# Cluster logits moved to TensorE and ScalarE, four slots of turned probabilities, first loads on two queues, and all written orders replaced

## The chip, the cores and the metric

The kernel runs on one core of a Trainium2 chip. The metric is the device time of one execution in microseconds (us). The engines are PE (TensorE, matrix products and transposes), DVE (VectorE), ACT (ScalarE), POOL (GpSimd) and SP (SyncE, which here only issues transfers). Each has its own in-order queue; they meet at semaphores.

## The reference, cut to what matters

The input is x, 8 batches of 512 rows of 256 values. Four layers follow one another, each added to x after a layer norm: cluster attention, a mixture of experts, landmark attention, and the same mixture of experts again.

```
x_r    = x.reshape(B, 64, 8, C)                      # 64 clusters of 8 rows
logits = einsum('bctd,cd->bct', x_r, w_assign)       # row . its own cluster's vector
w      = softmax(logits, axis=-1)                    # over the 8 rows of a cluster
ck, cv = weighted sums of k and v over each cluster
y      = softmax([scores with earlier ck, scores with own group's k]) @ [cv, v]
```

The mixture of experts sends each row to the one expert of eight with the highest router probability. Landmark attention inverts a 64x64 kernel per head with six iterations of matrix products. Everything is fp32.

## The kernel before, in words

x stays in SBUF in the tile X from the first load to the last store. The work is two blocks. In the first (`cluster_attention`) the eight batches 0 to 7 go through cluster attention, and the experts of batches 0 to 3 (group m0) run among batches 4 to 7. In the second (`landmark_attention`) the batches go through landmark attention, with the other expert groups (m1, m2, m3, and d7, the last batch, dense) among them. A group's tokens are routed (`ln`, `rn`, `rx`, `lg`, `lt`, `c1` to `s4`), scattered to DRAM by expert (`sc`, POOL, L274), loaded (`ld`, SP), turned and multiplied (`tt`, `ty`), stored (`st`) and gathered back (`ga`, `co`).

A batch of cluster attention is a prelude and 16 units. The prelude: `xn` (normalised rows, DVE L759, with L754 and the layer norm where statistics are due), `xT0`, `xT1` (turned on PE L947, brought out by ACT L885), the cluster logits, `q0 q1 k0 k1` (PE L958; DVE L800 and L808 bring them out; ACT L880 copies the keys), `xb`, `xbT`, `ckv` (weighted rows and the clusters' k and v), `v0`, `v1`. The cluster logits are four DVE instructions (`lg`, L767: xn times the row's cluster vector, summed to one value per row); PE turns the 128x4 result to 4x128 (`lgT`, L950); DVE takes maxima and subtracts (L774, L776); ACT takes the exponential (`lexp`, L888); DVE sums, inverts and multiplies (`lsum`, L783 to L787); PE turns the weights back (`wT`, L963), and DVE spreads them over the clusters of a tile with the table own16 (L793).

A unit u is four heads of 128 query rows: `score` (PE L1001, four units at once), `mask` (DVE L839), `max` (DVE L845), `shift` (POOL L727), `exp` (ACT L913), `turn` (PE L1010, brought out by ACT L919 to one of two slots of pT), `weigh` (PE L1023, 64 small products). `norm` (DVE L853, L855) divides, `yT` and `pj` project (PE L1031, L1037), and DVE adds to X (L864).

PE's results go through a ring of seven PSUM banks (`Ring`), claimed in the order of PE's entries; a claim waits until the bank's last user has emptied it. What each engine does and when is not computed in the kernel: the tables CLUSTER_ORDER and LANDMARK_ORDER hold one written list per engine, whose entries are `batch.item` or `group.item`, and each engine walks its own list. In LANDMARK_ORDER the entries R i.g and N i.g are the two products of iteration i for head group g on PE (L1520 and L1533); DVE and POOL work lies between them.

All first loads are issued by SP: x of batch 0 in one transfer of 512 KB, 13 tables and weights that share one semaphore, then the rest of x. The first user of any of the 13 (DVE before L767, PE before q0, POOL before L720) waits for all of them. POOL's L720 adds the projection's bias to a batch of X.

Of the kernel before, what the change touches and what calls it, by code (L numbers as in the profile page):

```python
# [7 lines left out]
ALU = mybir.AluOpType  # L8
# [575 lines left out]
def cluster_attention(nc, X, stats, ident, norm, w, experts, qkv, targets):  # L584

    with ExitStack() as ctx:
# [19 lines left out]
        wassign = sb("wassign", [P, NT, C])  # L606
# [4 lines left out]
        own16 = sb("own16", [P, 32])  # L611
# [5 lines left out]
        dump = sb("dump", [P, C])  # L617
        logit = sb("logit", [P, NT])
        lrow = sb("lrow", [NT, T // NT])
        lmax = sb("lmax", [NT, 16])  # L620
        lexp = sb("lexp", [NT, T // NT])
        lsum = sb("lsum", [NT, 16])
# [10 lines left out]
        pT = sb("pT", [P, 2, HQ, P])  # L633
# [9 lines left out]
        s_x = [sem(f"x_loaded{b}") for b in range(B)]  # L643
        s_ident = sem("identity")
        s_const = sem("const_loaded")
# [5 lines left out]
        s_logit = sem("logit_ready")  # L651
        s_lexp = sem("logit_exp")
        s_lsum = sem("cluster_softmax_steps")
        s_lw = sem("cluster_weights")
# [14 lines left out]
        LOADS = 16 * 13  # L669
# [29 lines left out]
        def _(pool):  # L699
# [38 lines left out]
        def _(dve):  # L738
# [4 lines left out]
            def body(item, n, par):  # L743
# [1239 lines left out]
```

## Time and profile before

| | us |
|---|---|
| median of 3 runs | 1219.05 |
| lowest, highest | 1217.95, 1221.56 |
| the profiled execution | 1219.83 |
| its span (first to last instruction) | 1217.9 |

| engine | busy us | share of the span |
|---|---|---|
| PE, products | 1017.4 | 84% |
| PE, weight loads | 727.8 | 60% |
| DVE | 805.8 | 66% |
| ACT | 623.0 | 51% |
| POOL | 481.5 | 40% |

The busy time of an engine is the union of its instructions. The shares are averages over stages with different limits. The last rows of cluster attention are added to X at 468 us; the landmark stage follows. In the rows below, a line such as L767 is that line of the kernel; "<-" after a bracket names what ended the idle time before the instruction.

### The profile page before, as it was taken

Reading aid. Unit: us, or ns where it says so; the run is one execution under the profiler, and the core shown is the slowest. Engines: PE = TensorE matmul, PEld = TensorE weight load, DVE = VectorE, ACT = ScalarE, POOL = GpSimd, SP = SyncE. Lnnn points to the kernel's source line nnn. Section 1 sums busy time; section 2 is a strip of 40 time slices with the busy share of each in tenths; the row PEclk is TensorE's granted clock in tenths of the full one; section 3 lists DMA queues with packets and bytes.
Section 4 is the critical chain, followed back from the end, with each engine's and each line's share of the span. In section 5 each row is a group of like instructions: output and inputs, shape, how many; then the busy total and the mean of one; then the engine's idle time right before and its main releaser. Section 6 shows DMA issues by size and latency. Waiting matters only on the chain. (4 is left out here: it accounts for less than half of the span.)

```text
span 1217.9 us, 37321 instructions
## 1 busy us (share of the span) xinstructions
PE 1017.4 (84%) x15173; PEld 727.8 (60%) x15173; DVE 805.8 (66%) x2036; ACT 623.0 (51%) x1371; POOL 481.5 (40%) x491
## 2 busy tenths in 40 slices
PE   4789888777999876887899988687899998776988
PEld 2566565544767654556666676555676776555653
DVE  4898889744868885677655565855653766564636
ACT  1456554542655544646555565245565575253640
POOL 2234434234334661058431346601642346415612
PEclk9899899867999997999999999688899988887998
DMA  9600000002212110002011101100131100102423
GB/s 316 222 3 2 2 3 2 2 10 88 71 55 62 29 33 16 2 31 68 11 53 29 57 12 45 48 1 19 45 109 33 45 15 19 44 18 97 130 83 105
DMA packets 51320, 62.08 MB, mean 51 GB/s; under 512 B 5712, under 2 KB 46416, under 8 KB 51152
## 3 DMA queue, kind: packets, MB, share of 16 engines
q1 hardware_dynamic: 45392, 43.94, 11.3%
q0 software_dynamic: 5760, 15.74, 4.1%
q8 instruction: 125, 2.05, 0.7%
q14 instruction: 43, 0.35, 0.1%
HBM read 30.04 MB, written 29.62 MB: 49 GB/s over the span
## 5 line engine op out<-in xcount | busy, mean ns | idle before, releaser
L727 POOL TENSOR_TENSOR a_pr<-a_pr,a_smax 128x512 f32<-128x512 f32 x128 | 133.2, 1041 | 241.5 <-DVE a_smax L845 232.1
L1185 POOL TENSOR_TENSOR b_tm<-b_aw,b_sq 128x320 f32<-128x320 f32 (+1 forms) x96 | 74.1, 775 | 151.4 <-ACT b_sq L1401 142.5
L1165 POOL TENSOR_TENSOR b_pa<-b_pa,b_amax 128x512 f32<-128x512 f32 x64 | 67.6, 1057 | 105.6 <-ACT b_pa L1373 100.6
L913 ACT ACTIVATE a_pr<-a_pr 128x512 f32<-128x512 f32 x128 | 78.3, 630 | 60.3 <-POOL a_pr L727 60.0
L919 ACT ACTIVATE a_pT<-a_bank 128x512 f32<-128x512 f32 x128 | 72.4, 595 | 64.2 <-PE a_bank L1023 32.5
L274 POOL DMA_INDIRECT rows_sorted<-f_rows,f_pos x60 | 58.7, 979 | 104.1 <-DVE f_pos L365 85.1
L839 DVE TENSOR_TENSOR a_pr<-a_bank,a_mask 128x512 f32<-128x512 f32 x128 | 82.9, 683 | 20.0 <-PE a_bank L1001 14.9
L1520 PE MATMUL b_bank<-b_aw 64*64 64x80 f32 x1536 | 78.1, 243 | 19.6 <-DVE b_aw L1304 17.5
L1010 PE MATMUL a_bank<-ident,a_pr 128*128 128x128 f32 x512 | 77.7, 291 | 16.7 <-ACT a_pr L913 15.8
L1533 PE MATMUL b_bank<-b_uq,b_sq 64*64 64x80 f32 (+1 forms) x1536 | 74.5, 236 | 18.0 <-DVE b_uq L1295 17.0
L1520 PEld LDWEIGHTS b_bank<-b_aw 64*64 64x64 f32 x1536 | 64.5, 141 | 40.4 <-issue 39.5
L1533 PEld LDWEIGHTS b_bank<-b_uq,b_sq 64*64 64x64 f32 x1536 | 62.3, 139 | 36.6 <-issue 35.7
L285 POOL DMA_INDIRECT f_rows<-results_sorted,f_pos x60 | 57.8, 964 | 65.7 <-issue 33.1
L845 DVE TENSOR_REDUCE a_smax<-a_pr 128x4 f32<-128x512 f32 x128 | 82.3, 676 | 0.3
L1174 POOL TENSOR_TENSOR b_pa<-b_pa,b_asum 128x512 f32<-128x512 f32 x64 | 67.4, 1053 | 31.9 <-DVE b_asum L1287 27.7
L1010 PEld LDWEIGHTS a_bank<-ident,a_pr 128*128 128x128 f32 x512 | 61.1, 148 | 31.2 <-issue 26.9
L1023 PE MATMUL a_bank<-a_V,a_pT 128*32 128x17 f32 x4096 | 59.1, 189 | 24.3 <-issue 14.0
L1295 DVE SCALAR_TENSOR_TENSOR b_uq<-b_aw,b_bank 128x320 f32<-128x320 f32 (+1 forms) x96 | 41.7, 435 | 56.5 <-ACT b_sq L1401 55.8
L1023 PEld LDWEIGHTS a_bank<-a_V,a_pT 128*32 128x32 f32 x4096 | 48.5, 114 | 49.5 <-issue 41.5
L1304 DVE SCALAR_TENSOR_TENSOR b_aw<-b_tm,b_bank 128x320 f32<-128x320 f32 (+1 forms) x96 | 42.0, 437 | 51.1 <-PE b_bank L1533 37.1
L552 PE MATMUL b_bank<-experts_w,f_xgT 128*128 x260 | 69.3, 397 | 1.5 <-ACT f_xgT L470 0.6
L958 PE MATMUL a_bank<-a_xT,a_wqkT 128*128 128x512 f32 x128 | 66.1, 656 | 1.2 <-ACT a_pT L919 0.8
(224 smaller groups left out, 2367.4 us busy)
## 6 DMA issues: line engine op xcount, KB each, us to landing
f_xg<-rows_sorted SPq DMA_DIRECT2D x42, 256.0 KB, 2.9
results_sorted<-f_yg SPq DMA_DIRECT2D x42, 256.0 KB, 2.4
rows_sorted<-f_yg SPq DMA_DIRECT2D x2, 2944.0 KB, 17.9
X<-in_x SPq DMA_DIRECT2D x8, 512.0 KB, 8.3
out<-X SPq DMA_DIRECT2D x7, 512.0 KB
experts_w<-in_e_wT SPq DMA_DIRECT2D x2, 1024.0 KB, 9.6
rows_sorted<-f_rows,f_pos POOLq DMA_INDIRECT x60
f_rows<-results_sorted,f_pos POOLq DMA_INDIRECT x60
```

Source lines behind the costliest of these rows:

```text
L552: last = mm(gb[:, 0:C], self.xgT[:, k % 3, kc, :], ew[:, kc, bass.ds(e, 1), :], start=(kc == 0), stop=(kc == 1))
L727: nc.gpsimd.tensor_tensor(out=pr[:, u % AHEAD], in0=pr[:, u % AHEAD], in1=smax[:, u % AHEAD, :].unsqueeze(2).broadcast_to([P, HQ, KEYS]), ...
L839: pre.emptied(V_.tensor_tensor(out=pr[:, u % AHEAD], in0=gb[:].rearrange("p (h k) -> p h k", h=HQ), in1=mask[:, u // 4, :].unsqueeze(1).br ...
L845: V_.tensor_reduce(out=smax[:, u % AHEAD, :], in_=pr[:, u % AHEAD], axis=AX.X, op=ALU.max)\
L913: nc.scalar.activation(pr[:, u % AHEAD], pr[:, u % AHEAD], ACT.Exp, scale=float(HD) ** -0.5)\
L919: pre.emptied(nc.scalar.activation(pT[:, u % 2], gb[:].rearrange("p (h q) -> p h q", h=HQ), ACT.Copy), n, item)
L1010: last = nc.tensor.transpose(gb[:, h * P:(h + 1) * P], pr[:, u % AHEAD, h, :], ident[:])
L1023: last = mm(O[32 * j:32 * j + 32, hd * DV:(hd + 1) * DV], pT[:, u % 2, h, 32 * j:32 * j + 32], V[j // 2][:, par, t, hd, :], start=True, st ...
L1165: nc.gpsimd.tensor_tensor(out=p, in0=p, in1=amax[:, (n * NA + u) % AHEAD].unsqueeze(2).broadcast_to([P, H8, M]), op=ALU.subtract).then_inc ...
L1185: nc.gpsimd.tensor_tensor(out=tm[:, a:b, k], in0=aw3[:, a:b, k], in1=sq[:, a:b, k], op=ALU.subtract).then_inc(s_tm, 1)
L1520: last = mm(I[gr][r, (s - a) * AW:(s - a + 1) * AW], aw[r, par, s, 0:M], aw[r, par, s, :], start=True, stop=True)
L1533: last = mm(I[gr][r, c], sq[r, s, 0:M], uq[r, s, k], start=True, stop=True)
```

## The change

The cluster logits are computed in another way. PE multiplies all clusters' vectors of a tile with xT (`lc`: eight products of 32x128 results, as the router's), so the result is 128 rows (32 per tile, of which 16 are clusters) by 128 tokens. DVE adds a table that is 0 where the token belongs to the cluster and -1e30 elsewhere, and takes the negated maximum; ACT takes the exponential with that as its bias and the sum as its second output; PE turns the 128x128 weights (`wT`), ACT brings them out, and the division is put into the copy of `xb` as a scale (`cinv`, one reciprocal on DVE). `lg`, `lgT` and DVE's `wT` are gone.

pT has four slots instead of two: `turn` of unit u waits for `weigh` of unit u-4 instead of u-2.

The first loads: x of batch 0 comes in two halves of 256 KB with a semaphore each; SP issues these, the q and k weights, the v weights and the projection's; ACT issues ten transfers (cluster vectors, ownc, bqk, tabq, tabk, parity, bv, tabc, mask, bp) ahead of its other work. Each group has its own semaphore, and each first user waits for its group alone.

All lists of CLUSTER_ORDER and LANDMARK_ORDER are replaced. The landmark stage has the same entries in another order.

```diff
-        pT = sb("pT", [P, 2, HQ, P])
+        TURNED = 4
+        pT = sb("pT", [P, TURNED, HQ, P])
...
-            sp.dma_start(X[:, 0:NT, :], xv[0]).then_inc(s_x[0], 16)
-            for dst, src in loads:
-                sp.dma_start(dst, src).then_inc(s_const, 16)
+            for i in range(2):
+                sp.dma_start(X[:, 2 * i:2 * i + 2, :], xv[0][:, 2 * i:2 * i + 2]).then_inc(s_x0[i], 16)
+            sp.dma_start(wqkT[:], cw[:, 0:2 * C].rearrange("(k p) n -> p k n", p=P)).then_inc(s_wqk, 16)
+            sp.dma_start(wvT[:], cw[:, 2 * C:3 * C].rearrange("(k p) n -> p k n", p=P)).then_inc(s_vw, 16)
+            sp.dma_start(wpT[:], w["a_w_projT"].rearrange("(k p) n -> p k n", p=P)).then_inc(s_late, 16)
...
-            pool.wait_ge(s_const, LOADS)
...
                 elif item == "xn":
 
+                    if n == 0:
+                        pool.wait_ge(s_late, LATE)
...
-                elif item == "lg":
+                elif item == "lc":
+
                     if n == 0:
-                        dve.wait_ge(s_const, LOADS)
-                        dve.wait_ge(s_zero, 1)
-                    for t in range(NT):
-                        dve.wait_ge(s_xn, n * NT + (t + 1))
-                        V_.tensor_tensor_reduce(
-                            out=dump[:], in0=xn[:, t, :], in1=wassign[:, t, :], scale=1.0, scalar=0.0,
-                            op0=ALU.mult, op1=ALU.add, accum_out=logit[:, t:t + 1]).then_inc(s_logit, 1)
-                        dve.wait_ge(s_logit, n * NT + (t + 1))
...
+                        dve.wait_ge(s_wa, WA)
+                    else:
+                        pre.filled_bank(dve, n - 1, "wT")
+                    gb = pre.filled_bank(dve, n, item)
+                    pre.emptied(V_.tensor_tensor(out=clog[:], in0=gb[:, 0:P], in1=ownc[:], op=ALU.add), n, item)
+                    pre.brought_out(dve, n, [item])
+                    V_.tensor_reduce(out=cmax[:], in_=clog[:], axis=AX.X, op=ALU.max, negate=True).then_inc(s_cmax, 1)
                 elif item == "lsum":
 
                     dve.wait_ge(s_lexp, n + 1)
...
+                    V_.reciprocal(cinv[:], csum[:]).then_inc(s_cinv, 1)
...
                 elif item == "lexp":
-                    pre.brought_out(act, n, ["lgT"])
-                    nc.scalar.activation(lexp[:], lrow[:], ACT.Exp).then_inc(s_lexp, 1)
+                    act.wait_ge(s_cmax, n + 1)
+                    nc.scalar.activation(clog[:], clog[:], ACT.Exp, bias=cmax[:], accum_out=csum[:]).then_inc(s_lexp, 1)
+                elif item == "wT":
+                    gb = pre.filled_bank(act, n, item)
+                    pre.emptied(nc.scalar.activation(wsel[:].rearrange("p t c -> p (t c)"), gb[:, 0:P], ACT.Copy),
+                                n, item)
...
-                    wait_later(act, s_pv, n * UNITS + (u - 1))
-                    pre.emptied(nc.scalar.activation(pT[:, u % 2], gb[:].rearrange("p (h q) -> p h q", h=HQ), ACT.Copy),
+                    wait_later(act, s_pv, n * UNITS + (u - TURNED + 1))
+                    pre.emptied(nc.scalar.activation(pT[:, u % TURNED], gb[:].rearrange("p (h q) -> p h q", h=HQ), ACT.Copy),
...
-                elif item == "lgT":
-                    pe.wait_ge(s_logit, (n + 1) * NT)
-                    last = nc.tensor.transpose(gb[0:NT, 0:P], logit[:], ident[:])
+                elif item == "lc":
+
+                    if n == 0:
+                        pe.wait_ge(s_wa, WA)
+                    pre.brought_out(pe, n, ["xT0", "xT1"], item)
+                    for kc in range(2):
+                        for t in range(NT):
+                            last = mm(gb[32 * t:32 * t + 32, 0:P], wassign[:, kc, 32 * t:32 * t + 32],
+                                      xT[:, kc, t * P:(t + 1) * P], start=(kc == 0), stop=(kc == 1))
...
                 elif item == "wT":
-                    pe.wait_ge(s_lw, n + 1)
-                    pe.nop(nofuse=True)
-                    last = nc.tensor.transpose(gb[:, 0:NT], lrow[:], ident[0:NT, 0:NT])
+                    pe.wait_ge(s_lexp, n + 1)
+                    last = nc.tensor.transpose(gb[:, 0:P], clog[:], ident[:])
```

In the orders, the stretch of PE's list in which group m0 is routed goes from

```
-        3.weigh14 3.weigh15 3.pj2 3.yT3 3.pj3 4.v1 4.score0 m0.rx0.0 m0.rx0.1 5.xT0 m0.lg0 m0.rx1.0 m0.rx1.1 m0.lt0
-        4.turn0 m0.lg1 m0.rx2.0 m0.rx2.1 m0.lt1 m0.lg2 m0.lt2 5.xT1 5.lgT 4.weigh0 m0.rx3.0 m0.rx3.1 m0.lg3 m0.lt3
-        4.turn1 4.turn2 4.turn3 m0.s2 4.score4 5.q0 4.weigh1 4.weigh2 5.k0 5.k1 4.weigh3 4.turn4 4.turn5 4.turn6
```

to

```
+        3.weigh13 3.weigh14 3.weigh15 3.pj2 3.yT3 3.pj3 4.turn0 5.xT0 4.turn1 5.xT1 4.turn2 4.turn3 4.score4
+        4.weigh0 5.lc 5.q0 m0.rx0.0 m0.rx0.1 4.weigh1 4.weigh2 m0.lg0 5.k0 m0.lt0 m0.rx1.0 m0.rx1.1 4.turn4 4.weigh3
+        m0.lg1 4.turn5 4.turn6 4.score8 m0.rx2.0 m0.rx2.1 m0.lt1 m0.lg2 4.turn7 5.k1 m0.rx3.0 m0.rx3.1 m0.lt2 m0.lg3
+        4.weigh4 m0.lt3 4.turn8 4.turn9 4.weigh5 4.weigh6 m0.s2 4.weigh7 4.yT0 5.wT 5.q1 5.xb 5.v0 4.turn10 m0.cT
```

and POOL's list there from `4.shift3 m0.sc0 m0.sc1 4.shift4 ... 4.shift7 m0.sc2 ... m0.sc6 4.shift8 m0.sc7 ... m0.sc15 4.shift9` to `4.shift11 m0.sc0 ... m0.sc15 4.shift12`.

## Rows read from the trace of the kernel before

**Rows 1.** The page, busy time (us, share of the span, instructions) of each engine.

```profile
PE 1017.4 (84%) x15173; PEld 727.8 (60%) x15173; DVE 805.8 (66%) x2036; ACT 623.0 (51%) x1371; POOL 481.5 (40%) x491
```

**Rows 2.** Windows: stretch, its length, busy of PE, PEld, DVE, ACT, POOL; clock; DMA share; GB/s.

```profile
0.00:37.00 37.00, 20.18 (x81) 11.18 (x89) 17.02 (x52) 7.16 (x14) 7.36 (x11) 0.95 1.00 328
37.00:230.00 193.00, 162.57 (x3160) 116.09 (x3144) 170.93 (x401) 102.61 (x200) 75.94 (x68) 0.93 0.07 24
230.00:300.00 70.00, 51.47 (x537) 31.81 (x536) 34.35 (x98) 29.45 (x57) 25.36 (x26) 0.68 0.11 38
300.00:467.00 167.00, 148.70 (x2829) 112.57 (x2828) 135.98 (x274) 95.84 (x207) 79.68 (x74) 0.99 0.16 49
467.00:1218.00 751.00, 634.45 (x8581) 456.20 (x8580) 447.50 (x1215) 387.98 (x894) 293.14 (x313) 0.91 0.15 46
```

**Rows 3.** Timeline, 0 to 62 us: start, length, engine, line, operation, count, idle before.

```profile
0.74 0.43 SPq L685 DMA_DIRECT2D X<-in_x  x1
5.37 1.41 DVE L754 BATCH_NORM_STATS2 stats<-X 128x6 f32<-128x256 f32 x4 [5.37 <-DMA X<-in_x]
...
12.66 2.51 POOL L720 TENSOR_TENSOR X<-X,a_bp 128x1024 f32<-128x1024 f32 x1 [6.97 <-DMA a_wassign<-in_a_w_assign]
12.68 0.60 ACT L885 ACTIVATE a_xT<-a_bank 128x512 f32<-128x512 f32 x1 [0.26 <-PE a_bank L947]
...
13.02 2.44 DVE L767 CUSTOM_DVE_ANT_0 a_dump<-a_xn,a_wassign 128x256 f32<-128x256 f32 x1
...
16.46 0.37 PE L950 MATMUL a_bank<-ident,a_logit 128*4 128x128 f32 x1 [3.81 <-DVE a_logit L767]
...
16.67 7.12 PE L958 MATMUL a_bank<-a_xT,a_wqkT 128*128 128x512 f32 x12
...
25.49 0.20 PE L963 MATMUL a_bank<-ident,a_lrow 4*128 4x4 f32 x1 [1.71 <-DVE a_lrow L787]
...
36.53 1.12 PE L1001 MATMUL a_bank<-a_keys,a_qT 32*64 32x256 f32 x32
```

**Rows 4.** DVE by line to 468 us: count, busy us, mean ns, idle before; then L767's min/median/max.

```profile
L767 DVE CUSTOM_DVE_ANT_0 a_dump<-a_xn,a_wassign 128x256 f32<-128x256 f32 x32 | 24.6, 770 | 2.1 <-DMA a_wassign<-in_a_w_assign 1.3
...
L767 DVE DVE_READ_ACCUMULATOR2_ANT a_logit<- 128x1 f32 x32 | 2.6, 80 | 0.0
L793 DVE TENSOR_TENSOR a_wsel<-a_bank,a_own 128x128 f32<-128x128 f32 x8 | 2.3, 285 | 1.6 <-PE a_bank L963 1.6
...
L774 DVE TENSOR_REDUCE a_lmax<-a_bank 4x16 f32<-4x128 f32 x8 | 2.2, 274 | 6.7 <-PE a_bank L950 6.7
...
L767 DVE CUSTOM_DVE_ANT_0 a_dump<-a_xn,a_wassign x32: 408/425/2472, 12.5 to 385.2; 128x256 f32<-128x256 f32 x32
```

**Rows 5.** Groups by line and form, whole span: the nearest kinds to what is added.

```profile
L1272 DVE RECIPROCAL b_esum<-b_esum 128x1 f32<-128x1 f32 x64 | 9.9, 155 | 24.9 <-PE b_bank L1483 24.5
L1237 DVE TENSOR_TENSOR b_k<-b_bank,b_k2max 128x128 f32<-128x128 f32 x32 | 9.3, 292 | 1.1
...
L500 PE MATMUL b_bank<-f_xT,experts_router 128*32 128x128 f32 x192 | 9.1, 313 | 4.6 <-ACT f_xT L443 4.5
...
L500 PE MATMUL a_bank<-f_xT,experts_router 128*32 128x128 f32 x64 | 4.3, 420 | 2.5 <-ACT f_xT L443 2.5
...
L950 PE MATMUL a_bank<-ident,a_logit 128*4 128x128 f32 x8 | 2.5, 315 | 8.2 <-DVE a_logit L767 8.2
```

**Rows 6.** Waits of ACT and DVE to 467 us: line, releaser, total us, times, longest.

```profile
ACT a_pT L919 <- PE a_bank L1023: 32.5, 26, 3.7
...
DVE a_rsum L853 <- remote: 17.3, 3, 12.1
```

**Rows 7.** Timeline of POOL: one of nine scatters in a row, 284.74 to 295.84 us.

```profile
286.03 0.96 POOL L274 DMA_INDIRECT rows_sorted<-f_rows,f_pos  x1 [0.31 <-issue]
```

**Rows 8.** Waits of PE from 467 us on.

```profile
PE b_bank L1520 <- DVE b_aw L1304: 17.5, 20, 1.6
PE b_bank L1533 <- DVE b_uq L1295: 17.0, 16, 6.4
```

More of the change, by code:

```diff
@@ new lines @@
+        0.xT0 0.xT1 0.lc 0.q0 0.k0 0.k1 0.wT 0.q1 0.xb 0.v0 0.xbT 0.ckv 0.v1 0.score0 0.turn0 0.turn1 0.turn2
+        0.turn3 0.weigh0 0.weigh1 0.score4 1.xT0 1.xT1 0.weigh2 0.weigh3 1.lc 1.q0 1.k0 0.turn4 0.turn5 0.turn6
+        0.score8 1.k1 0.turn7 1.wT 1.q1 0.weigh4 0.weigh5 0.weigh6 0.weigh7 0.turn8 0.turn9 0.turn10 0.score12 1.xb
+        0.turn11 0.yT0 1.v0 1.xbT 0.pj0 1.ckv 1.v1 0.weigh8 0.weigh9 0.weigh10 0.weigh11 0.turn12 0.turn13 0.weigh12
+        0.weigh13 0.turn14 0.yT1 0.turn15 0.weigh14 1.score0 0.weigh15 0.pj1 0.yT2 2.xT0 2.xT1 0.pj2 2.lc 2.q0 2.k0
@@ new lines @@
+        1.turn0 1.turn1 1.turn2 1.score4 1.turn3 2.k1 2.wT 1.weigh0 1.weigh1 1.weigh2 1.weigh3 1.turn4 2.q1 0.yT3
+        1.turn5 1.turn6 1.score8 2.xb 1.weigh4 1.turn7 0.pj3 1.yT0 2.v0 1.weigh5 1.weigh6 1.weigh7 1.turn8 1.turn9
+        1.turn10 1.score12 1.turn11 1.weigh8 1.weigh9 1.weigh10 1.weigh11 2.xbT 1.pj0 1.yT1 2.ckv 2.v1 1.turn12
+        1.turn13 1.turn14 2.score0 1.turn15 1.pj1 1.yT2 1.weigh12 1.weigh13 1.weigh14 1.weigh15 1.pj2 3.xT0 3.xT1
+        2.turn0 3.lc 2.turn1 2.turn2 2.score4 2.turn3 3.q0 3.k0 3.k1 2.turn4 2.turn5 2.turn6 2.weigh0 2.weigh1
@@ new lines @@
+        2.weigh2 2.weigh3 2.score8 1.yT3 3.wT 3.q1 2.turn7 3.xb 2.weigh4 2.weigh5 2.weigh6 2.weigh7 3.v0 2.turn8
+        2.turn9 2.turn10 3.xbT 2.score12 2.weigh8 1.pj3 2.turn11 3.ckv 3.v1 2.yT0 2.turn12 2.turn13 2.turn14
+        2.weigh9 2.weigh10 2.weigh11 3.score0 2.pj0 2.yT1 2.turn15 2.weigh12 2.weigh13 2.weigh14 3.turn0 3.turn1
+        3.turn2 3.turn3 3.score4 2.weigh15 2.pj1 2.yT2 2.pj2 4.xT0 4.xT1 3.weigh0 3.weigh1 3.weigh2 3.weigh3 4.lc
+        4.q0 4.k0 3.turn4 3.turn5 3.turn6 2.yT3 3.score8 3.weigh4 3.weigh5 3.weigh6 3.turn7 4.k1 4.wT 4.q1 2.pj3
@@ new lines @@
+        4.weigh4 m0.lt3 4.turn8 4.turn9 4.weigh5 4.weigh6 m0.s2 4.weigh7 4.yT0 5.wT 5.q1 5.xb 5.v0 4.turn10 m0.cT
+        m0.bi0 m0.bi1 4.turn11 4.pj0 5.xbT 5.ckv 4.score12 5.v1 4.yT1 4.pj1 4.weigh8 4.weigh9 4.weigh10 4.weigh11
+        4.turn12 4.turn13 4.yT2 4.turn14 5.score0 4.turn15 4.weigh12 4.weigh13 4.weigh14 4.weigh15 m0.tt0 m0.tt1
+        4.pj2 m0.tt2 m0.ty0 6.xT0 6.xT1 5.turn0 m0.tt3 m0.ty1 m0.ty2 m0.tt4 m0.tt5 5.turn1 5.turn2 m0.ty3 m0.ty4
+        5.turn3 5.score4 5.weigh0 6.lc 5.weigh1 5.weigh2 5.weigh3 4.yT3 m0.tt6 m0.tt7 m0.ty5 6.q0 5.turn4 6.k0 6.k1
@@ new lines @@
+        5.turn5 5.turn6 m0.tt8 5.score8 5.turn7 m0.ty6 m0.ty7 6.wT m0.ty8 6.q1 m0.tt9 5.turn8 m0.tt10 m0.tt11
+        5.weigh4 5.weigh5 5.weigh6 5.weigh7 6.xb 5.turn9 5.turn10 m0.ty9 5.score12 5.turn11 6.v0 6.xbT 4.pj3 m0.tt12
+        5.yT0 6.ckv 6.v1 5.turn12 5.turn13 5.turn14 5.weigh8 5.weigh9 5.weigh10 5.weigh11 6.score0 5.turn15 5.pj0
+        5.yT1 m0.ty10 5.weigh12 5.weigh13 5.weigh14 5.weigh15 m0.tt13 7.xT0 7.xT1 m0.ty11 6.turn0 m0.ty12 m0.ty13
+        6.turn1 6.turn2 6.turn3 5.pj1 5.yT2 6.score4 6.weigh0 6.weigh1 6.weigh2 7.lc 6.weigh3 m0.tt14 m0.tt15 7.q0
@@ new lines @@
+        5.pj2 5.yT3 m0.ty14 m0.tt16 6.turn4 m0.tt17 7.k0 6.turn5 6.turn6 7.k1 6.score8 6.turn7 m0.ty15 m0.ty16 5.pj3
+        m0.tt18 m0.ty17 7.wT 7.q1 m0.tt19 6.yT0 6.turn8 6.turn9 6.turn10 6.weigh4 6.weigh5 6.weigh6 6.weigh7 7.xb
+        6.score12 6.turn11 7.v0 7.xbT m0.tt20 m0.ty18 m0.ty19 7.ckv m0.tt21 m0.tt22 6.turn12 6.turn13 6.turn14
+        7.score0 6.weigh8 6.weigh9 6.weigh10 6.weigh11 6.turn15 m0.ty20 m0.ty21 m0.ty22 6.pj0 7.turn0 7.turn1
+        7.turn2 7.score4 6.weigh12 6.weigh13 6.weigh14 7.turn3 7.v1 6.yT1 6.pj1 6.yT2 6.weigh15 7.turn4 7.turn5
@@ L1928, in _tables @@
     tabc = R[:ncl][:, dims].T[:, None, :] * parity[:, :, None]
-    own16 = (np.arange(P)[:, None] // per == np.arange(32)[None]).astype(np.float32)
+    ownc = np.where(np.arange(P)[None] // per == np.arange(P)[:, None] % 32, 0.0, -1e30)
     row = np.arange(P)
```

642 lines of the change are left out of this document (308 added, 334 removed).

## The prediction

> **What bounds the kernel now.** Start with the busy shares of the page: TensorE (PE) is busy 84% of the span, VectorE (DVE) 66% [rows 1]. No engine is full, so the stages are read one by one [rows 2]. Up to 37 us everything hangs on one chain from the first rows of x to the first score; PE is busy 20.18 of 37 us. From 37 to 230 us (the rest of batch 0 to the last rows of batch 3, with the preludes of batches 1 to 4) DVE is busy 170.93 of 193 us (89%) and PE 162.57 (84%): DVE is the tighter engine and PE stands close behind. From 230 to 300 us the four batches' tokens are routed to experts; DVE is busy 34.35 of 70 us, PE 51.47 at a granted clock of 0.68. From 300 to 467 us PE is busy 148.70 of 167 us (89%) and DVE 135.98 (81%): here PE is the tighter. From 467 us on it is the landmark stage, 751 us, in which the change touches nothing but the order of the entries.
>
> **The first chain.** The first rows of x release DVE at 5.37 us. The cluster logits (L767) then hold everything: the second of batch 0's four takes 2.44 us, because GpSimd adds the bias to X at L720 from 12.66 us for 2.51 us and the two end together. The transposed xT is ready at 13.28 us (12.68 + 0.60), yet PE can turn the logits only at 16.46 us, and q0, queued behind it on PE, starts at 16.67 us. PE later stands 1.71 us before the weights' transpose (25.49 us), for DVE's last softmax step. The first score starts at 36.53 us [rows 3].
>
> In the new kernel the logits are PE work on xT (lc), so they can start at 13.3 us where their bias has landed. Eight matmuls of this shape (two instructions each, 16 in all) took 4.3/4 = 1.08 us in the cluster stage and 9.1/12 = 0.76 us later [rows 5]; with the clock still low I take 1.08. So q0 starts near 14.4 instead of 16.67 us: 2.3 us. The wait of 1.71 us before wT goes too, since wT now needs the exponential alone, which is four DVE and ScalarE (ACT) steps of 0.3 us behind lc, long done when k1 is multiplied (its 7.12 us of q0, k0, k1 stay). What is late next is the ACT queue: wT is now brought out behind both pairs of k's copies. That eats little or nothing of it, but the bounds are 1 us (only part of the first gain) and 8 us (the scores' masks and maxima also overlap as the new order alternates them). I take **4 us**. Splitting x's first load lets two of four statistics start before 5.37 us; the last two still wait for all 512 KB, so I count it at nothing (a loss of 0.5 us or a gain of 0.5 us is possible). The ten loads now issued by ACT take its queue 0.43 us each by the issue of x's first rows [rows 3], 4.3 us; ACT has nothing to do before 11.8 us, which hides them. In these 37 us the DMA engines are full already (share 1.00, 328 GB/s) [rows 2]: two queues can change which bytes come first, not how fast they come.
>
> The Trainium skill, on its page "DMA: Bandwidth & Descriptors", section "Issuing engines are not separate DMA queues", says that DMAs started by different engines run on the same 16 DMA engines and interleave, and that several issuers save only the time of issuing. By that rule the second queue is worth nothing, and loads from ACT may even slip between the two halves of x; the full DMA share of the first stretch agrees. The sum would lose only the half microsecond already in its bounds.
>
> **What leaves DVE and what comes.** Per batch leave [rows 4]: four L767, 24.6/8 = 3.08 us, their accumulator reads, 2.6/8 = 0.33, L774 0.28 and four more of such small steps on 4 partitions (L776, L783, L785, L787), which I price like it, 1.10, and L793 0.29: 5.1 us. An undisturbed L767 takes 425 ns where their mean is 770, so 32 x 345 = 11 us of it all is time in which GpSimd was served. Per batch come: an addition of the mask to 128x128 logits, 0.29 us by L1237, a maximum over 128x128 which I price alike at 0.29 (below it the reduction of 4x128, 0.27; above, 0.77, an L767 with all its disturbance), and a reciprocal of 128x1, 0.155 by L1272 [rows 4, 5]. Sum 0.74 us. DVE is relieved of 4.4 us a batch, 35 us over eight, at least 24 if all of GpSimd's 11 us lands on another DVE instruction.
>
> PE pays 0.76 to 1.08 us for lc less 2.5/8 = 0.31 for the turned logits, and for wT a transpose whose moving side is 128 wide like that one's, 0.31, instead of 0.20 at 25.49 us: **0.55 to 0.9 us more per batch** on PE [rows 3, 5]. ACT takes wT's copy, at most the 0.60 us of the 128x512 copy at L885 [rows 3]; its busy time of 102.61 in 193 us hides that [rows 2].
>
> **37 to 230 us.** Four preludes lie in it: DVE is relieved of 4 x 4.4 = 17 us out of 170.93; PE gets 4 x 0.7 = 3 more, 166 of 193. The bound passes from DVE to PE, which then leaves 27 us of room. With both engines so near each other the order never packs them fully; now 22 us of DVE's time and 30 of PE's are idle. I take half of what DVE loses: **9 us** (bounds 0 and 17). The four slots of turned probabilities belong here. ACT stood 32.5 us before the copy at L919 for a weighting on PE to free the slot [rows 6]; with four slots it doesn't, and PE can turn four units and then weigh four. The row is idle time of an engine that isn't the bound; PE itself then waited only where banks filled, so I give the slots nothing beyond the 9 us. Without them the new order would stall, as it turns three or four units before it weighs one.
>
> **230 to 300 us.** In the old order DVE has done four masks and the logits of batch 5 when the positions are ready (s3); in the new one it has done twelve masks, eight more maxima, a norm, q0, k0 and k1 of batch 5: half a batch's masks and maxima and most of a prelude. A whole batch fills 170.93/4 = 43 us of DVE [rows 2]; this is about 13 us of it by estimate (10 to 20), pulled under a wait in which DVE is idle half the time. Against it all 16 scatters stand in one block on GpSimd, behind shift11, where the old order had a last block of nine. Each takes 0.96 us and starts 0.31 us after the one before has ended [rows 7], 16 x 1.27 = 20.3 us in which shift12 of batch 4 can't start, and then exp12, turn12 and the weighings behind it on PE's queue. In the old block DVE stood 12.1 us for PE [rows 6]. PE has other entries for most of that time in the new order: 5.q1 2.4 us (a third of the 7.12) and score12 1.1 by rows 3, and xb, v0, ckv, v1, two projections and four weighings, which I put at 9 us, 13 in all. So 13 us gained, up to 8 lost: **5 us** (bounds -8 and 16).
>
> **300 to 467 us.** PE is the bound: three batches' lc cost it 2 us; DVE's relief of 13 us shortens only the end of the stage, where the last masks, maxima and combined rows follow one another. I take a gain of **2 us** (bounds -4 and 9).
>
> **467 us on.** The same 176 hand-overs of the iterations (entries R and N) are on PE in both; PE waited 17.5 us in 20 waits at L1520 and 17.0 us in 16 at L1533 [rows 8], 0.96 us each. Counting PE's order, 20 of the 176 have at most one other entry between them in the old order and 28 in the new. The mean distance falls from 5.56 to 5.07 from R to N and rises from 3.73 to 4.49 from N to R. This speaks for neither. **0 us**, bounds -14 and 14.
>
> **The sum.** 4 + 9 + 5 + 2 + 0 = 20 us. The profiled execution took 1219.83 us (its span 1217.9 and 1.9 around it), 0.8 us over the median of 1219.05: 1219.05 - 20 = **1199 us**. The forecast's own range is 1188 to 1212.
>
> **Rivals.** *The landmark order wins too.* PE is idle 751 - 634 = 117 us there [rows 2]; if the new order removes a third of the 34.5 us of waits at L1520 and L1533 and the like share of the rest, 15 to 20 us come on top: 1182. For it: the whole table is new; against: the counts above.
> *PE takes over at once.* Then the 9 and the 5 us shrink to 2 and 0 and PE's 5 us of new work stands against the head's 4: 1219 - 4 - 2 + 2 = about 1215. For it: PE's 84% and 89%; against: PE was idle 30 us beside a busy DVE.
> *The change doesn't shorten the head.* If lc waits for its own loads until 16.4 us, 4 us fall away: 1203, inside the forecast.
> *Slower: tighter iterations.* Place: the hand-overs R to N and N to R of the landmark stage on PE. Price 0.96 us for each that is caught uncovered. 36 were; the cluster stage gives 20 us back, so from 21 more (57 of 176) the kernel is slower. The count of close pairs grows by 8 only, 8 us; but durations on DVE and GpSimd shift such pairs, and with 30 more and little gained in the routing it is 1228.
>
> **Chances.** Forecast 0.45, landmark order wins too 0.19, PE takes over 0.20, slower 0.16. What can just be told from no change is 0.3%, 3.7 us: within 1215.4 to 1222.7 fall 0.08 (a good third of the third case, and edges of the last). Faster 0.76, same 0.08, slower 0.16. Range 1176 to 1224.
>
> **What would show it.** Right: q0 near 14.4 us and the first score near 32.5; 230 us (ln of the first group) near 217; positions of the first group 14 to 18 us earlier than 264; the landmark stage beginning near 447 and lasting 751 within 14 us; DVE 30 us less busy; PE's granted clock over 0.68 in the routing. Wrong: a landmark stage off by more than 14 us either way; a DVE wait of over 12 us beside the scatters; x's statistics after 6 us.

## The result and the profile after

The changed kernel takes **1184.32 us** (median of 9 runs, 1182.58 to 1192.72) beside 1219.93 us for the kernel before (10 runs): ratio 0.9723, 95% interval 0.9696 to 0.9751. That is 34 us faster (30 to 37), where 20 were forecast; the time lies inside the range and 4 us under the low end of the forecast's own.

All parts below are read from one profiled execution of each kernel. That of the changed kernel took 1194.68 us, 10 us over its median; where this shows is said at the landmark stage. The page, busy time of each engine:

```profile
PE 1013.2 (85%) x15293; PEld 727.9 (61%) x15293; DVE 765.1 (64%) x1948; ACT 624.5 (52%) x1387; POOL 482.3 (40%) x491
```

Beside [rows 1] VectorE (DVE) lost 40.7 us of work; TensorE (PE) has 120 more instructions and yet 4 us less busy time, and the other two are unchanged. An engine total tells nothing of where 34 us went. The windows of the kernel after, with the cuts of [rows 2] (stretch, length, busy of PE, weight loads, DVE, ACT, POOL, granted clock, DMA share, GB/s):

```profile
0.00:37.00 37.00, 21.02 (x115) 12.30 (x115) 17.90 (x50) 8.82 (x18) 9.42 (x14) 0.97 1.00 330
37.00:230.00 193.00, 171.39 (x3493) 123.83 (x3493) 164.30 (x391) 119.84 (x240) 82.25 (x74) 0.96 0.07 22
230.00:300.00 70.00, 57.79 (x909) 39.71 (x908) 44.61 (x104) 36.11 (x80) 31.20 (x31) 0.88 0.20 66
300.00:467.00 167.00, 145.36 (x2305) 104.38 (x2303) 108.62 (x248) 86.42 (x185) 65.67 (x61) 0.87 0.13 39
```

From 37 to 230 us the order of the two has turned: before, DVE was busy 170.93 us and PE 162.57; now PE 171.39 and DVE 164.30. Each stretch holds more work of later batches than it did before, so for the gain the cuts must go by events, not by time. Events taken from the two timelines: the first score of batch 0 (36.5 before, 31.0 after), the layer norm `ln` of the first group (233.0, 218.8), the positions (264.0, 246.0), the `ln` of the second group, where cluster attention ends (472.6, 441.8), and the end (1217.9, 1192.8). The same windows cut at the first score, the first `ln` and the second. Before:

```profile
36.50:233.00 196.50, 164.55 (x3200) 117.23 (x3200) 173.95 (x417) 103.11 (x200) 75.94 (x68) 0.93 0.07 25
233.00:472.60 239.60, 199.27 (x3331) 143.91 (x3331) 172.22 (x378) 125.30 (x264) 105.36 (x100) 0.90 0.15 46
472.60:1217.90 745.30, 633.83 (x8578) 456.01 (x8578) 443.09 (x1192) 387.98 (x894) 292.83 (x312) 0.91 0.15 46
```

After:

```profile
31.00:218.80 187.80, 163.05 (x3316) 118.14 (x3316) 163.15 (x387) 112.32 (x220) 80.30 (x72) 0.95 0.10 35
218.80:441.80 223.00, 191.87 (x3328) 137.78 (x3320) 151.14 (x330) 118.28 (x258) 101.04 (x96) 0.89 0.16 50
441.80:1192.80 751.00, 639.50 (x8578) 461.13 (x8578) 438.81 (x1192) 387.05 (x894) 293.80 (x312) 0.89 0.14 46
```

The head gave 5.5 us, the stretch to `ln` 8.7, the routing and batches 5 to 7 16.6: 30.8 us in cluster attention. Within the last stretch the way from `ln` to the positions gave 3.8 (31.0 to 27.2 us) and the rest 12.8. The landmark stage shows 751.0 us against 745.3 in this pair of executions. In the profiled executions of eight kernels with its new order it took 739.4 to 751.0 us (mean 744.8), in five with the old one 745.3 to 750.5 (mean 747.0), each as the end less the second `ln`. So the execution profiled has a landmark stage at the long end, some 6 us over the mean, and the means of the two orders are 2 us apart.

The head, from the timeline of the kernel after (start, length, engine, line, operation, count, idle before and what ended it):

```profile
5.37 0.75 DVE L751 BATCH_NORM_STATS2 stats<-X 128x6 f32<-128x256 f32 x2 [0.55 <-DMA X<-in_x]
...
12.77 1.08 PE L961 MATMUL a_bank<-a_xT,a_wassign 128*32 128x128 f32 x16 [0.78 <-ACT a_xT L884]
13.78 7.26 PE L969 MATMUL a_bank<-a_xT,a_wqkT 128*128 128x512 f32 x12
...
20.88 0.27 PE L973 MATMUL a_bank<-ident,a_clog 128*128 128x128 f32 x1
...
31.02 1.12 PE L1016 MATMUL a_bank<-a_keys,a_qT 32*64 32x256 f32 x32 [0.18 <-issue]
```

The second half of x lands at 5.37 us, as all of it did before [rows 3]; two of the four statistics are done by then, so that the last ends at 6.12 us in place of 6.78. lc (L961) waits only for xT's copy, q0 starts at 13.78 us in place of 16.67, and the transpose of the weights (L973) has no wait before it where L963 had one of 1.71. The added DVE work, by line to 442 us (count, busy, mean ns, idle before):

```profile
L767 DVE TENSOR_REDUCE a_cmax<-a_clog 128x1 f32<-128x128 f32 x8 | 2.3, 287 | 0.3
L765 DVE TENSOR_TENSOR a_clog<-a_bank,a_ownc 128x128 f32<-128x128 f32 x8 | 2.3, 282 | 4.0 <-PE a_bank L961 4.0
```

### The profile page after: what moved, and what is told of

Read it like the earlier page. It is cut to its first block, busy times and chain, and to the rows that moved or that the text cites. A ratio compares the mean times of both kernels' runs of the same rounds, so it can differ in the third digit from the quotient of the medians.

```text
span 1192.8 us, 37476 instructions
## 1 busy us (share of the span) xinstructions
PE 1013.2 (85%) x15293; PEld 727.9 (61%) x15293; DVE 765.1 (64%) x1948; ACT 624.5 (52%) x1387; POOL 482.3 (40%) x491
## 4 chain that ended last, share of the span: by engine, by line
PE 34%; DVE 12%; ACT 5%; issue 5%; POOL 5%; another core or an unknown queue 1%; DMA 1%; ACTq 0%; DVEq 0%; POOLq 0%; SPq 0%
PE b_bank L1447 3%; PE b_bank L552 3%; PE b_bank L1550 3%; PE b_bank L1537 3%; PE b_bank L1522 3%; PE b_bank L1570 2%; PE b_bank L1493 2%; PE b_bank L1453 2%; PE b_bank L1564 2%; POOL rows_sorted L274 2%; PE b_bank L1500 2%; DVE b_nmax L1283 1%; DVE b_amax L1296 1%; PE b_bank L1514 1%; POOL b_pa L1182 1%
## 5 line engine op out<-in xcount | busy, mean ns | idle before, releaser
L1550 PE MATMUL b_bank<-b_uq,b_sq 64*64 64x80 f32 (+1 forms) x1536 | 73.7, 235 | 26.5 <-DVE b_uq L1312 23.6
L1537 PE MATMUL b_bank<-b_aw 64*64 64x80 f32 x1536 | 77.0, 240 | 16.4 <-DVE b_aw L1321 15.4
L1418 ACT ACTIVATE b_sq<-b_bank 128x320 f32<-128x320 f32 x96 | 42.2, 439 | 44.8 <-PE b_bank L1537 29.7
L969 PE MATMUL a_bank<-a_xT,a_wqkT 128*128 128x512 f32 x128 | 63.0, 629 | 0.0
L1447 PE MATMUL b_bank<-b_xT,qkv_w 128*128 128x512 f32 x128 | 61.1, 620 | 1.6 <-ACT b_xT L1351 1.6
## 6 DMA issues: line engine op xcount, KB each, us to landing
X<-in_x SPq DMA_DIRECT2D x7, 512.0 KB, 10.8
```

What stands on the lines that cost most here:

```text
L1447: last = mm(gb[:], wq[:, kc, blk * P:(blk + 1) * P], xT[:, kc, :], start=(kc == 0), stop=(kc == 1))
L1537: last = mm(I[gr][r, (s - a) * AW:(s - a + 1) * AW], aw[r, par, s, 0:M], aw[r, par, s, :], start=True, stop=True)
L1550: last = mm(I[gr][r, c], sq[r, s, 0:M], uq[r, s, k], start=True, stop=True)
```

## The experiments

Eleven kernels ran, each timed in five rounds beside the kernel before. "The new code" means all of the change but its two order tables. As no effect of the landmark order can be told (3, 4), kernels are compared across it. Times in us that compare two of them come from the difference of their ratios, times 1219.9, with the two intervals combined.

**1. The new code in the old orders.** The old list of the cluster stage with the entries renamed, and the old landmark list:

```diff
-CLUSTER_ORDER, LANDMARK_ORDER = the new tables
+CLUSTER_ORDER, LANDMARK_ORDER = the old tables, and in the first:
+PE    n.lgT is called n.lc
+DVE   n.lgT is called n.lc; n.lg and n.wT go
+ACT   n.wT comes, ahead of the first entry whose PE partner follows wT
+5.lc stands ahead of 5.q0 (PE, DVE), 5.lexp ahead of 5.k0 (ACT)
```

> The changed kernel with the old lists: lc takes lgT's place, lg and DVE's wT are dropped, ACT's wT is put ahead of the first ACT entry whose PE partner follows wT, and 5.lc and 5.lexp stand beside 5.q0 and 5.k0. Theory A (the prediction's terms: the head 4 us, DVE's relief by half in the DVE-bound stretch 9 us, whatever the order): about 13 us under before, 1206. Rival B (the relief is only worth something once the lists are rewritten around it): the head alone, 5 us, about 1215.

Measured: 1217.79 us, ratio 0.9971 (0.9947 to 0.9996), 3.5 us faster than before (0.5 to 6.5): that is with the rival, which gave the head alone (5 us), and far from the 13 us of theory A. The head is all there (first score at 30.7 us). What it gave is spent for a while and comes back: the first score of batch 3 starts at 170.3 us (before 168.4, after 154.0), the first `ln` at 229.4 (233.0 before) and the second at 467.8 (472.6), so 4.8 us of it are left where cluster attention ends. From its first score to its second `ln`, one window of each, before, this kernel and after:

```profile
36.50:472.60 436.10, 363.83 (x6531) 261.15 (x6531) 346.17 (x794) 228.41 (x464) 181.30 (x168) 0.91 0.12 37
```

```profile
30.70:467.80 437.10, 365.36 (x6636) 264.37 (x6636) 319.67 (x717) 230.74 (x478) 180.87 (x168) 0.91 0.13 41
```

```profile
31.00:441.80 410.80, 354.92 (x6636) 255.92 (x6636) 314.29 (x716) 230.60 (x478) 181.33 (x168) 0.92 0.13 43
```

DVE is relieved of 26.5 us and the stage is as long as before, to 1 us. The waits from 37 to 230 us of the kernel with the old orders say where part of the freed time went (line, releaser, total us, times, longest):

```profile
PE a_bank L1025 <- ACT a_pr L919: 13.2, 9, 5.3
...
DVE a_pr L827 <- PE a_bank L1016: 16.9, 12, 3.0
```

In the kernel before these were:

```profile
PE a_bank L1010 <- ACT a_pr L913: 14.2, 10, 5.3
...
DVE a_pr L839 <- PE a_bank L1001: 6.1, 6, 1.8
```

and in the kernel after:

```profile
PE a_bank L1025 <- ACT a_pr L919: 7.2, 4, 3.0
...
DVE a_pr L827 <- PE a_bank L1016: 10.5, 10, 1.7
```

With the old lists DVE stands 10.8 us longer for the scores before a mask, and PE's waits for the exponentials stay at 13 to 14 us: time taken off DVE became DVE waiting. Only with the new lists are PE's waits halved.

The Trainium skill, on its page "Perfetto Trace Analysis", section "Identifying the Most-Contended Engine", says to take the engine with the highest occupancy as the most contended, judging TensorE by its weight loads or its arithmetic and not by its matmul time, and to optimise it first. DVE had 89% of the stretch from 37 to 230 us and the weight loads 60% (116.09 of 193 us) [rows 2]. Read so, the relief itself should have paid; here the measurement decides against that reading, as 26.5 us off that engine gave none in the stage while the order stood.

**2. The same with the first loads back on one queue**, all under one semaphore, x of batch 0 in one transfer:

```diff
-act.dma_start(wassign[:], ...) and nine more; x in two halves
+sp.dma_start(X[:, 0:NT, :], xv[0]).then_inc(s_x0[0], 16)
+for dst, src in loads: sp.dma_start(dst, src).then_inc(s_wa, 16)
```

> As the run before it, and all first loads again on SP in the old sequence with one semaphore, x's first rows in one transfer; the logits stay on PE. The prediction's reading (the head's gain comes from the logits leaving DVE, the loads are worth 0.5 us either way): within 1 us of new_code_old_orders, first score near 32 us. Rival (the loads, each waited for alone, make the head's gain): 4 to 5 us longer, first score near 36 us.

Measured: 1217.46 us, ratio 0.9949 (0.9925 to 0.9973); first score at 30.9 us. Against the first experiment that is 2.7 us (4.2 either way) in favour of one queue: no gain of the second can be told. The first score comes as early without it, so the head's 5.5 us come from the logits leaving DVE. The run agrees with the Trainium skill's rule on issuing engines, on which the prediction draws (page "DMA: Bandwidth & Descriptors", section "Issuing engines are not separate DMA queues").

**3. The change with the old landmark list, and 4. the kernel before with the new one.**

```diff
-LANDMARK_ORDER = { the new table }      3: in the kernel after
+LANDMARK_ORDER = { the old table }
-LANDMARK_ORDER = { the old table }      4: in the kernel before
+LANDMARK_ORDER = { the new table }
```

> The changed kernel with the old LANDMARK_ORDER. The prediction's 0 for the landmark order: the same as the changed kernel, 1184 within 4 us. Rival 1 (the landmark order wins too, in the runs that aren't the profiled one): 10 us or more over it, 1194 or more. Rival 2 (the profiled executions' 745 against 751 us: the new landmark order loses): 5 us faster, 1179.

> The kernel before with only its LANDMARK_ORDER replaced by the new one. The prediction's 0: 1220 within 4 us. Rival 1 (the new landmark order wins 10 us or more): 1210 or less. Rival 2 (it loses, as the stretch from the first group's norm to the end read 5.7 us longer in the profiled execution): 1225.

Measured: 1191.81 us, ratio 0.9747 (0.9706 to 0.9787), and 1223.11 us, ratio 1.0010 (0.9982 to 1.0038). The landmark order is worth 2.9 us (6 either way) in one and 1.2 us of loss (3.4 either way) in the other: nothing that can be told, and no gain of 10 us or more.

**5. The old logits in the new orders.** The kernel before with four slots and both new tables:

```diff
-PE    n.lc                 +n.lgT at its place; n.wT moved behind n.q1
-DVE   n.lc                 +n.lgT at its place, n.lg up to four entries ahead
+DVE   n.wT behind n.q1; 4.lsum ahead of 2.pj3
-ACT   n.wT
```

> The kernel of before with its logits on DVE and all its loads on one queue, but with the new orders of both stages and four slots of turned probabilities. The turned logits stand where the new order has lc, the four dot products are up to four entries ahead of it, wT stands behind q1 on PE and DVE. Nothing is left out of the computation. Theory 1 (orders and code pay only together: the new lists pack DVE and PE tightly, which needs the 4.4 us per batch that leave DVE): the head is lost (5 us), DVE is the bound again to 220 us, 8 x 4.4 = 35 us of DVE's time come back, of which over half shows: 1204 to 1222. Theory 2 (the orders carry the gain whatever the code): all but the 5 us of the head stays, 1188 to 1195.

Measured: 1222.72 us, ratio 1.0014 (0.9990 to 1.0039). The old logits in the new orders are no faster than before: theory 1, just over the top of its range. Together with the first experiment this makes a table of four, as ratios to before: old logits in old orders 1; new code, old orders 0.9971; old logits, new orders 1.0014; both 0.9723. Neither half shows over 4 us alone. A caution: where lg, lgT and wT stand in that list was my choice, and PE's waits from 37 to 230 us show some of it:

```profile
PE a_bank L1010 <- ACT a_pr L913: 11.6, 6, 3.7
PE a_bank L950 <- DVE a_logit L767: 6.0, 3, 3.6
PE a_bank L963 <- issue: 5.0, 3, 3.0
```

11 us stand before the turned logits (L950) and the turned weights (L963), two hand-overs that the new code has made shorter. So this run alone doesn't tell the time that DVE's work takes from the lateness of its results. The next two leave every entry where it is and put only work back.

**6. Four unused dot products per batch back on DVE, 7. eight of them.** The kernel after, orders and all, with the work of the old lg done again and thrown away:

```diff
                 elif item == "lc":
                     ...
                     gb = pre.filled_bank(dve, n, item)
                     pre.emptied(V_.tensor_tensor(out=clog[:], ...), n, item)
+                    for t in range(NT):          # 7: 2 * NT
+                        V_.tensor_tensor_reduce(out=dump[:], in0=xn[:, t, :], in1=other[:], ...,
+                            accum_out=logit[:, t:t + 1]).then_inc(s_logit, 1)
+                        dve.wait_ge(s_logit, n * NT + (t + 1))
                     pre.brought_out(dve, n, [item])
```

> The kernel of after with four more dot products of the old kind on DVE in each batch (in lc, results unused), nothing else changed. They cost DVE 0.5 to 0.85 us each, 2.0 to 3.4 per batch, 16 to 27 over eight. Theory 1 (what left DVE is what the new order spends): in the first four batches, where DVE is 87% busy, over half of it shows, and in the head all of it, 10 to 20 us slower than after: 1194 to 1204. Theory 2 (PE is the bound once the order is good): it costs the head its 2 to 3 us and no more, 1186 to 1189.

> The kernel of after with eight more dot products on DVE in each batch (results unused) where the last such kernel had four, which cost 15.0 us of DVE's busy time in the cluster stage and 6 to 7 us of the whole. Theory 1 (DVE's time costs in proportion as long as PE stands close behind): 13 to 15 us over after, 1197 to 1201. Theory 2 (with more load DVE alone is the bound, so that the second four cost nearly all of their 15 us): 19 to 24 over after, 1203 to 1208. Theory 3 (PE is the bound and hides it): 8 to 10, 1192 to 1194.

Measured: 1193.14 us, ratio 0.9777 (0.9736 to 0.9817), and 1217.17 us, ratio 0.9967 (0.9947 to 0.9987). The first four cost 6.6 us (6 either way), the second four 23.2 (5.5 either way), all eight 29.8 (4.2 either way): nearly all that the change had brought. The cluster stage of the two, as above:

```profile
31.10:452.00 420.90, 354.63 (x6636) 255.39 (x6636) 329.29 (x773) 230.62 (x478) 181.38 (x168) 0.92 0.13 42
```

```profile
32.00:466.70 434.70, 360.24 (x6636) 257.18 (x6636) 341.39 (x828) 230.83 (x478) 181.02 (x168) 0.92 0.13 40
```

Over the kernel after, DVE got 15.0 and 27.1 us of work and the stage 10.1 and 23.9 us of length. With 341 us of DVE work, five less than the kernel before had, the stage is 434.7 us long, one less than before. No logits moved here, and no entry: the new lists live on what left DVE. Whether it is the time or the lateness isn't told apart by these two either, as the added products stand between the logits and their maximum, and ScalarE waits for that maximum. Its waits to 470 us, of the kernel after, of six and of seven, and PE's longest kind from 37 to 230 us, of seven:

```profile
ACT a_clog L887 <- DVE a_cmax L767: 2.4, 2, 2.0
ACT a_clog L897 <- DVE a_cmax L777: 8.1, 3, 5.4
ACT a_clog L897 <- DVE a_cmax L777: 15.9, 4, 7.7
PE a_bank L1035 <- ACT a_pr L929: 12.8, 9, 3.6
```

PE hardly waited for the weights themselves (0.4 us before L983 in seven), but the exponentials stand behind that maximum in ScalarE's queue, and PE's waits for them grow from 7.2 to 12.8 us. The products put anywhere else in DVE's list would separate the two; that wasn't run. For six, the medians put the cost nearer to theory 2 (a few us) and the profiled execution nearer to theory 1 (10.1 us in the stage); the second four went beyond theory 2 of the seventh run: 30 us in all where 19 to 24 were given, and 23.2 us for 12.1 us of added work, where that theory had nearly all of the work and no more. I don't know why the second four cost more than the first, and more than their own time. That some slack was left in DVE's list, which the first four used up, and that the maximum came later still (the waits above), both fit, but no run shows it.

**8. Four slots alone.** The kernel before:

```diff
-pT = sb("pT", [P, 2, HQ, P])
+pT = sb("pT", [P, 4, HQ, P])
-wait_later(act, s_pv, n * UNITS + (u - 1))
+wait_later(act, s_pv, n * UNITS + (u - 3))
-pT[:, u % 2]                    +pT[:, u % 4]
```

> The kernel of before with four slots of turned probabilities in place of two, nothing else. Theory 1 (the slots are worth something only to an order that turns several units ahead of a weighing): within 1 us of before, 1219 to 1223. Theory 2 (the 32.5 us in which ScalarE stood ahead of the copy for a slot were part of the bound): 4 to 8 us faster, 1214 to 1218.

Measured: 1217.32 us, ratio 0.9969 (0.9947 to 0.9991), 3.8 us faster (1 to 6.5). Waits of ACT to 467 us:

```profile
ACT a_pT L919 <- PE a_bank L1010: 24.7, 20, 3.7
```

The wait for a weighing to free the slot, 32.5 us in [rows 6], is no longer among ACT's longest; ACT now waits for PE to turn the unit. The stages don't show where the 3.8 us are: the second `ln` is at 473.1 us (472.6 before), and the profiled execution ended 1 us later than before's. So theory 2 has the median on its side, at its lower edge, and no stage of a trace. It also means that most of the 3.5 us of the first experiment, which has the four slots too, may be theirs by the medians; by the traces they are the head's, of which 4.8 us are left at the second `ln` there, where this kernel has none. The two readings stand open. What the slots are worth inside the new lists wasn't tried: these turn up to four units ahead of a weighing, and with fewer slots they would stand still.

**9. The scatters in two blocks of eight.** The kernel after, GpSimd's list:

```diff
-m0.sc0 ... m0.sc15 4.shift12 4.shift13 4.shift14 4.shift15
+m0.sc0 ... m0.sc7 4.shift12 4.shift13 4.shift14 4.shift15 m0.sc8 ... m0.sc15
```

> The kernel of after with shift12 to shift15 of batch 4 put between the eighth and the ninth scatter of the first group on GpSimd, where all sixteen stood in one block. Theory 1 (the block of 20 us holds up exp12 and what follows it on PE, 8 us of which showed in the routing): 4 to 8 us faster than after, 1176 to 1180. Theory 2 (PE and DVE have other entries for that time, and the scatters gate the experts of the first group instead): no change or up to 4 us slower, 1184 to 1188.

Measured: 1187.58 us, ratio 0.9734 (0.9699 to 0.9770), the same as after within 5.5 us. Windows from the positions to the first score of batch 5 and to that of batch 6, of this kernel:

```profile
243.80:265.40 21.60, 16.33 (x247) 11.39 (x239) 18.90 (x43) 9.29 (x20) 12.09 (x13) 1.00 0.14 50
265.40:326.40 61.00, 51.67 (x867) 38.74 (x868) 32.47 (x65) 30.23 (x71) 29.05 (x26) 0.89 0.25 79
```

and of the kernel after:

```profile
246.00:278.00 32.00, 23.66 (x253) 15.19 (x246) 19.07 (x42) 8.98 (x19) 19.74 (x20) 0.73 0.27 91
278.00:326.00 48.00, 46.45 (x862) 35.11 (x861) 31.79 (x63) 30.44 (x73) 21.41 (x18) 1.00 0.21 62
```

A teaching case: batch 5's first score comes 12.6 us earlier (265.4 against 278.0 us, of which 2.2 were there at the positions already), and batch 6's at 326.4 and 326.0 us, at the same time. What was gained at the first is given back at the second, where PE is busy 51.67 of 61.00 us against 46.45 of 48.00: 7.8 us more of idle time and 5.2 more of busy time at a lower clock (0.89 against 1.00).

**10. The new lists to batch 4, 11. the new lists from the first group's layer norm on.** The kernel after with its cluster list spliced from both:

```diff
 10: new list up to 4.score0 (PE), 4.mask0 (DVE), 4.exp0 (ACT), 3.shift15 (POOL)
+    what is left, in the old order
 11: old list up to m0.rx0.0 (PE), m0.ln (DVE), m0.rn0 (ACT), m0.sc0 (POOL)
+    what is left, in the new order
```

> The kernel of after, with the cluster stage's new lists up to the first score of batch 4 on PE (first mask of 4 on DVE, first exponential of 4 on ScalarE, shift15 of batch 3 on GpSimd) and behind it the rest in the old order. Theory 1 (the first four batches carry most of the gain: with the old lists 139.6 us lie between the first scores of batches 0 and 3, with the new 123.0): 15 to 20 us of the order's 28 are kept, 1197 to 1204. Theory 2 (the gain of the first batches is given back where DVE waits for the routing anyway, and the new routing stretch earns the rest): under 8 us are kept, 1209 to 1216.

> The kernel of after, with the cluster stage's old lists up to the layer norm of the first routed group, and behind it what is left in the new order. Theory 1: the stretch from there on carries the smaller part, 8 to 13 us of the order's 28 are kept, 1204 to 1210. Theory 2 (the routing stretch and batches 5 to 7 earn most): 18 us or more are kept, 1190 to 1199. If this one and the kernel with the new lists up to batch 4 together keep clearly less than 28 us, the parts hang together across the cut.

Measured: 1196.48 us, ratio 0.9816 (0.9792 to 0.9839), and 1202.74 us, ratio 0.9857 (0.9835 to 0.9880). Over the new code in the old orders, the first four batches' part brings 18.9 us (4 either way) and the part behind them 13.9 (4 either way), 32.8 together, and the whole 30.3 (4.5 either way). The parts add up within these intervals: each pays without the other, and the first does so without the new routing stretch. Theory 1 holds for both, each time with some 1 us more than its range had (1197 to 1204 and 1204 to 1210 us).

## Why the prediction was right or wrong

**Right in direction and in most of its marks.** The first `ln` was put near 217 us and came at 218.8; the positions were put 14 to 18 us early and came 18.0 early; DVE has 40.7 us less where 30 was put; the granted clock between 230 and 300 us is 0.88 where [rows 2] have 0.68; the last of x's statistics start at 5.37 us as before. Cluster attention ended 30.8 us earlier where 20 were put. The second queue at nothing: experiment 2 shows no gain. The landmark order at nothing: experiments 3 and 4 show none, to 6 and 3.4 us, which also clears away the rival that it wins too and the slower one, tighter iterations. The rival by which lc waits for its loads fell: it waited 0.78 us, for xT's copy.

**The head: 4 us forecast, 5.5 measured.** lc took 1.08 us, as priced, but started at 12.77 us, 0.5 ahead of the 13.3 put, as x in two halves had its last statistics done 0.66 us sooner, a gain that the prediction bounded at 0.5 and counted at nothing. Its reason for the 1.08, a clock still low, isn't in the granted clock, which is 1.00 in that stretch (12.7 to 13.8 us). q0 was put at 14.4 and started at 13.78, so that 2.9 us came from there in place of 2.3. The wait of 1.71 us went too, which makes 4.6 of the 5.5. The term was right in mechanism and too cautious in the sum.

Two rows were read too far. The second L767 and GpSimd's addition don't end together: by [rows 3] the addition ends at 15.17 us (12.66 + 2.51) and L767 at 15.46 (13.02 + 2.44). And the 12.1 us in which DVE stood beside the old scatters are put down to no engine in [rows 6] ("remote"), not to PE.

**DVE's and PE's new work.** The addition and the maximum took 282 and 287 ns, priced at 0.29 each. lc cost PE 0.70 us a batch on the mean (5.6 us over eight), the turned weights 0.275.

**The stretch to 230 us: 9 us, 8.7 measured between first score and `ln`.** The size is right and the reason given for it was not: "I take half of what DVE loses". By itself the relief gives nothing there. With the old lists that way takes 198.7 us (30.7 to 229.4), against 196.5 before, and with the old logits in the new lists 208.1 (33.9 to 242.0). What gives the 9 is the relief and the new list together, and neither alone; that the size came out is luck.

**230 us on: the terms that were mis-sized.** 5 us were put on 230 to 300 and 2 on 300 to 467; from `ln` to `ln` the trace shows 16.6. Two steps failed. The first is "up to 8 lost" to the block of 16 scatters. The block is there, and DVE stands beside it in two waits of 6.4 and 5.8 us whose releaser the trace doesn't name, but experiment 9 opened it in the middle and won nothing (1.3 us slower, 5.5 either way): what it gained at batch 5 was gone at batch 6. Without that deduction the term is the 13 us that the prediction had for the overlap. The second is "PE is the bound: three batches' lc cost it 2 us", with 2 us of gain on balance. PE's busy time from `ln` to `ln` fell from 199.27 to 191.87 us though it runs about as many matmuls (3328 for 3331, not quite the same ones), lc among them. The forecast took PE's time as given.

**"PE takes over at once"**, the rival at 1215 with a chance of 0.20, is the one whose premise is nearly true: PE is the busier engine in the windows after. It fell because PE's idle time shrank with the waits: in the cluster stage from 72.3 us (436.10 - 363.83) to 55.9 (410.80 - 354.92).

**Where the 34 us went, then.** Of the 25.3 us by which the stage behind the head is shorter, 16.4 are idle time of PE and 8.9 are PE's busy time. The cleanest pair for it is experiment 1 against the kernel after, since both have the same 6636 matmuls: 437.1 to 410.8 us, of which 15.9 are idle time (71.7 to 55.9) and 10.4 busy time (365.36 to 354.92). The head gives 5.5 more. That PE's idle and busy time shrank is read from the traces; that it takes the relief and the lists together is shown by the table of four, and experiments 6 and 7 show the same from the other side.

**Open.** Whether the new lists live on DVE's time or on how early its logits come; why the second four dot products cost over three times the first (medians; 13.8 against 10.1 us in the profiled stage); where the 3.8 us of the four slots are, and what the slots are worth under the new lists; and which entries of the new list do the work, since only its two halves were told apart.

## What to carry to other kernels

Work taken off the busiest engine and a new order of the entries can each be worth next to nothing and together be worth 3%. Here time freed on an engine in a hand-written order turned into waiting until the order was written again to use it, and the order packed for the lighter load failed when the load came back. So try the four combinations before giving the credit to one of them, and when only a part can be done, price it by such a run and not by "half of what the engine loses". An event that an experiment brings 12 us forward earned nothing if the next one, 50 us later in the same trace, comes when it did: follow a gain to the next milestones before counting it. The same holds for a loss, as the first experiment's head shows, which was gone at batch 3 and there again at the second `ln`.

## What the runs showed of the hardware

**TensorE's busy time is not a property of its instructions.** The kernel after did its 6636 matmuls of the cluster stage in 354.92 us; the same ones took 365.36 us in the old orders and 360.24 us with eight dot products a batch on DVE.
```profile
122.00:170.30 48.30, 39.34 (x798) 28.62 (x797) 35.75 (x67) 25.42 (x52) 19.75 (x18) 0.89 0.01 2
```

```profile
114.60:154.00 39.40, 36.47 (x803) 27.10 (x803) 32.48 (x66) 25.70 (x51) 15.62 (x15) 1.00 0.01 3
```

Nearly the same matmuls: 39.34 us busy at a clock of 0.89 with PE idle 9 of 48 us, and 36.47 us at the full clock with PE idle 3 of 39. A better order earned its idle time and 2.9 us of busy time on top. I had priced PE's time as fixed.

**A DVE instruction with two inputs in SBUF, beside GpSimd.** An old L767 took 408 ns at best [rows 4]. The same operation in experiment 6 took on the mean (DVE by line to 467 us):

```profile
L772 DVE CUSTOM_DVE_ANT_0 a_dump<-a_xn,a_other 128x256 f32<-128x256 f32 x32 | 19.6, 611 | 0.8
```

611 ns, so that about a third of its time is over what such an instruction needs at best. The Trainium skill, on its page "SBUF — State Buffer", section "SBUF: two separate sides", says that the port pair shared by DVE and GpSimd is locked for a whole instruction by whichever starts first, among them a DVE instruction with two SBUF inputs where GpSimd's reads SBUF too, and the other blocks fully. The case in [rows 3] agrees: GpSimd's addition to X ran from 12.66 to 15.17 us, and the L767 that started at 13.02 ended at 15.46 us, 0.29 us after it.
